# Feed-forward weights rounded from a transposed copy, in two attention stages instead of one

## The edit

The inputs now hold a transposed copy of each weight matrix beside the original (`ffn_t0`, `ffn_t1`, `ffn_t2`). The largest value of a row is still found on DVE in the original layout; the inverses of 512 rows go through HBM and come back copied to all partitions. POOL multiplies tiles of the transposed copy (two blocks of 128 rows by 512 columns) by them. The rounding constant is added and taken away by ACT twice in the first stage, and by DVE and then ACT in the second. PE's transposes and the copies from PSUM are gone. Of the 14 blocks of 512 columns, six (38 tiles, 40 searches for the largest value) are rounded in the first stage and eight (32 tiles, 28 searches) in the second. To make room, the low part of the queries and the normalised x are kept in HBM for a while, two staging tiles instead of four carry the context, and the last stage reads its weights in the new layout, the last block of 192 columns in one product instead of two.

```diff
+    q_low_dram = scratch("q_low_dram", [HD0, H0 * T], F32)
+    xnT_dram = scratch("xnT_dram", [2, P, KT // 2 * T], F32)
+    inverse_dram = scratch("inverse_dram", [NQ, P], F32)
+    q_dram = scratch("q_dram", [2, -(-FF // BANK), P, KT, BANK], BF16)
+    qd_dram = scratch("qd_dram", [P, FT, D], BF16)
...
+        class Whole:
+            def __init__(self, q, blocks, rows, turned, inverses):
+                self.q, self.blocks, self.rows, self.turned, self.inverses = q, blocks, rows, turned, inverses
+                self.tops, self.top_end, self.pairs, self.pair_start = [], [], [], []
+                for n, (z, i) in enumerate(blocks):
+                    for tile in range(4 * i, min(4 * i + 4, KT if z == 2 else FT)):
+                        self.tops += [(z, tile, part) for part in range(3 if z == 2 else 1)]
+                    self.top_end.append(len(self.tops) - 1)
+                    self.pair_start.append(len(self.pairs))
+                    self.pairs += [(n, z, i, m) for m in range((FT if z == 2 else KT) // 2)]
...
+            def dve_find_top(self, m):
+                z, tile, part = self.tops[m]
+                height = min(P, FF - tile * P) if z < 2 else P
+                cols = min(D, FF - part * D) if z == 2 else D
+                n, slot = z * FT + tile, m % len(self.rows)
+                top = w_parts[:, tile // 4, tile % 4, part:part + 1] if z == 2 else w_top[0:height, n:n + 1]
+                dve.wait_ge(*self.wf_in[slot].at(16 * (m // len(self.rows) + 1)))
+                dve.tensor_reduce(top, self.rows[slot][0:height, 0:cols], AX_X, ALU.max,
+                                  apply_absolute_value=True).then_inc(*self.q.topped.up())
...
+            def dve_scales(self, block):
+                z, i = self.blocks[block]
+                n0, count = self.row_columns(z, i)
+                top, scale, inverse = (t[:, n0:n0 + count] for t in (w_top, w_scale, w_inverse))
+                dve.wait_ge(*self.q.topped.now())
+                if z == 2:
+                    dve.tensor_reduce(top, w_parts[:, i], AX_X, ALU.max).then_inc(*s.small.up())
+                    dve.wait_ge(*s.small.now())
+                dve.tensor_scalar(scale, top, 1.0 / QMAX, 1e-8, ALU.mult, ALU.max).then_inc(*s.small.up())
+                dve.wait_ge(*s.small.now())
+                dve.reciprocal(inverse, scale).then_inc(*self.q.inverted.up())
...
+            def pool_multiply(self, r):
+                block, z, i, m = self.pairs[r]
+                width = self.width_of(z, i)
+                tile, wt_in, _, times = self.tile(r)
+                both = tile[:, 0:2 * width].rearrange("p (z n) -> p z n", z=2)
+                if m == 0:
+                    pool.wait_ge(*self.q.inverse_in.at(16 * (block + 1)))
+                pool.wait_ge(*wt_in.at(16 * (times + 1)))
+                pool.tensor_tensor(both, both,
+                                   self.inverses[block % 2][:, 0:width].unsqueeze(1).broadcast_to([P, 2, width]),
+                                   ALU.mult).then_inc(*self.q.scaled.up())
...
+            def act_shift(self, r):
+                z = self.width_of(*self.pairs[r][1:3])
+                tile = self.tile(r)[0]
+                act.wait_ge(*self.q.scaled.at(r + 1))
+                act.activation(tile[:, 0:2 * z], tile[:, 0:2 * z], ACT.Copy, bias=ROUND).then_inc(*self.q.shifted.up())
+            def act_round(self, r):
+                z = self.width_of(*self.pairs[r][1:3])
+                tile = self.tile(r)[0]
+                act.wait_ge(*self.q.shifted.at(r + 1))
+                act.activation(tile.bitcast(BF16)[:, 0:2 * z], tile[:, 0:2 * z], ACT.Copy,
+                               bias=-ROUND).then_inc(*self.q.rounded.up())
...
+            def dve_shift(self, r):
+                z = self.width_of(*self.pairs[r][1:3])
+                tile = self.tile(r)[0]
+                dve.wait_ge(*self.q.scaled.at(r + 1))
+                dve.tensor_scalar(tile[:, 0:2 * z], tile[:, 0:2 * z], ROUND, None,
+                                  ALU.add).then_inc(*self.q.shifted.up())
...
+            def sp_load_rows(self, m):
+                z, tile, part = self.tops[m]
+                height = min(P, FF - tile * P) if z < 2 else P
+                first, cols = part * D, min(D, FF - part * D) if z == 2 else D
+                slot, count = m % len(self.rows), len(self.rows)
+                if m >= count:
+                    sp.wait_ge(*self.q.topped.at(m - count + 1))
+                sp.dma_start(self.rows[slot][0:height, 0:cols],
+                             a[f"ffn_w{z}"][tile * P:tile * P + height, first:first + cols]).then_inc(
+                                 *self.wf_in[slot].up(16))
...
+                _, z, i, m = self.pairs[r]
+                tile, wt_in, spilled, times = self.tile(r)
+                width = self.width_of(z, i)
+                if times:
+                    sp.wait_ge(*spilled.at(16 * times))
+                sp.dma_start(tile[:, 0:2 * width].rearrange("p (z n) -> p z n", z=2),
+                             self.turned_place(a[f"ffn_t{z}"].rearrange("(k p) n -> p k n", p=P), z, i, m)).then_inc(
+                                 *wt_in.up(16))
...
+            def sp_spill(self, r):
+                _, z, i, m = self.pairs[r]
+                tile, _, spilled, _ = self.tile(r)
+                width = self.width_of(z, i)
+                destination = (self.turned_place(qd_dram, z, i, m) if z == 2
+                               else q_dram[z, i, :, 2 * m:2 * m + 2, 0:width])
+                sp.wait_ge(*self.q.rounded.at(r + 1))
+                sp.dma_start(destination, tile.bitcast(BF16)[:, 0:2 * width].rearrange(
+                    "p (z n) -> p z n", z=2)).then_inc(*spilled.up(16))
...
+            def sp_send_inverses(self, block):
+                n0, count = self.row_columns(*self.blocks[block])
+                sp.wait_ge(*self.q.inverted.at(block + 1))
+                sp.dma_start(inverse_dram[n0:n0 + count, :].rearrange("n p -> p n"), w_inverse[:, n0:n0 + count],
+                             allow_slow_non_contiguous=True).then_inc(*self.sent[block % 2].up(16))
+            def sp_load_inverses(self, block):
+                n0, _ = self.row_columns(*self.blocks[block])
+                width = self.width_of(*self.blocks[block])
+                sp.wait_ge(*self.sent[block % 2].at(16 * (block // 2 + 1)))
+                if block >= 2:
+                    sp.wait_ge(*self.q.scaled.at(self.pair_start[block - 1]))
+                sp.dma_start(self.inverses[block % 2][:, 0:width],
+                             inverse_dram.rearrange("n p -> (n p)")[n0 * P:n0 * P + width].partition_broadcast(P)
+                             ).then_inc(*self.q.inverse_in.up(16))
...
         def latent_stage():
             phase = ExitStack()
+            rows = [sb(phase, f"wf_rows{i}", [P, D]) for i in range(3)]
+            turned = [sb(phase, "wf_turned", [P, 2 * BANK])]
...
+            flat = xnT.rearrange("p k n -> p (k n)")
+            turned += [staged[2][:, 0:2 * BANK], flat[:, 0:2 * BANK], flat[:, 2 * BANK:4 * BANK]]
+            inverses = [staged[3][:, i * BANK:(i + 1) * BANK] for i in range(2)]
+            q_low_parts = [z[1].rearrange("p k n -> p (k n)") for z in (c_high, c_low)]
...
                 n = place[piece]
-                return staged[n % 4], stage_in[n % 4].at(16 * (n // 4 + 1))
+                return staged[tile_of[n]], stage_in[tile_of[n]].at(16 * times[n])
...
+            whole = Whole(whole_b, [(0, 0), (1, 0), (2, 0), (0, 1), (1, 1), (2, 1)], rows, turned, inverses)
+            LAG = 16
+            SLOTS = {("mm", 0, 0, 0): "find", ("mm", 0, 1, 1): "settle", ("mm", 1, 0, 0): "find",
+                     ("mm", 1, 1, 1): "settle", ("vmm", 0, 0, 0): "find", ("vmm", 0, 0, 3): "settle",
+                     ("vmm", 1, 0, 0): "find", ("vmm", 1, 0, 3): "settle"}
...
+                if n == 0 or n == LATENTS:
+                    return steps
+                slotted, slot = [], (n - 1) * len(SLOTS) // 2
+                for step in steps:
+                    if step in SLOTS:
+                        slotted.append((SLOTS[step], slot, 0, 0))
+                        slot += SLOTS[step] == "settle"
+                    slotted.append(step)
+                return slotted
...
             def act_chunk(n, half):
                 high = c_high[n % 2][:, 4 * half:4 * half + 4, :]
+                if n == 1:
+                    act.wait_ge(*b.q_low_sent.at(32))
                 if n >= 2:
                     act.wait_ge(*b.made.at(made_by[n - 2]))
-                if n < LATENTS:
-                    tile, ready = arrived("c", 2 * n + half)
-                    act.wait_ge(*ready)
-                    src = tile[:, 0:4 * CH].rearrange("p (k n) -> p k n", k=4)
-                else:
-                    src = xnT[:, 4 * half:4 * half + 4, :]
+                tile, ready = arrived("c", 2 * n + half)
```

(186 more changed lines are left out.)

168 lines of the change are left out of this document (43 added, 125 removed).

## The computation

```python
def _quant_w(W):
    ws = jnp.max(jnp.abs(W), axis=1, keepdims=True) / QMAX
    ws = jnp.maximum(ws, 1e-08)
    Wq = jnp.clip(jnp.round(W / ws), -QMAX, QMAX)
    return (Wq, ws)
...
Wgq, wsg = _quant_w(Wg)      # Wg, Wu: 2752 x 1024
Wuq, wsu = _quant_w(Wu)
gate = jnp.einsum('td,id->ti', q, Wgq) * s * wsg.T
up = jnp.einsum('td,id->ti', q, Wuq) * s * wsu.T
h = jax.nn.silu(gate) * up
q2, s2 = _quant_act(h)
Wdq, wsd = _quant_w(Wd)      # Wd: 1024 x 2752
out = jnp.einsum('ti,di->td', q2, Wdq) * s2 * wsd.T
```

## The kernel as it stood

| | |
|---|---|
| median of 3 runs | 2076.06 us (2073.72 to 2079.92) |
| the profiled execution | 2073.63 us, span 2072.3 us |
| PE busy | 1921.7 us (93%) |
| DVE busy | 1279.9 us (62%) |
| ACT busy | 859.2 us (41%) |
| POOL busy | 547.2 us (26%) |
| share of PE in the chain that ended last | 80% |

### One profiled run, no edit

How to read it: one execution, slowest core, us unless ns; L and a number is a source line. 1 busy time by engine, 2 the same in 40 slices (tenths; PEclk the granted TensorE clock), 3 DMA queues, 4 the chain that set the end, 5 groups by cost and what they waited for, 6 DMA issues and landing times.

```text
span 2072.3 us, 29643 instructions
## 1 busy us (share of the span) xinstructions
PE 1921.7 (93%) x11932; PEld 1411.5 (68%) x11932; DVE 1279.9 (62%) x1612; ACT 859.2 (41%) x1409; POOL 547.2 (26%) x264
## 2 busy tenths in 40 slices
PE   7899999999997999999999998889999999988977
PEld 5799999999996777777777886523333333376833
DVE  3444454545544788888976764757777775266465
ACT  2211111111112666666564452146776777635421
POOL 0000000000000556554520000146777777510000
PEclk9999999999998999999999998979999999999989
DMA  5533434333225756665634424723433320045052
GB/s 181 171 116 99 127 91 124 100 115 100 77 77 159 214 189 201 202 197 198 215 124 142 162 99 104 185 83 79 99 80 82 92 66 1 21 153 212 1 190 77
DMA packets 154808, 259.30 MB, mean 125 GB/s; under 512 B 36477, under 2 KB 102321, under 8 KB 147505
## 3 DMA queue, kind: packets, MB, share of 16 engines
q1 hardware_dynamic: 154673, 257.42, 41.3%
HBM read 192.39 MB, written 61.76 MB: 123 GB/s over the span
## 4 chain that ended last, share of the span: by engine, by line
PE 80%; DVE 11%; ACT 4%; issue 2%; DMA 2%; SPq 0%; POOL 0%; ACTq 0%; DVEq 0%
PE psum L490 11%; PE psum L1732 7%; PE psum L1749 5%; PE psum L473 4%; PE psum L471 4%; PE psum L472 4%; PE psum L458 4%; PE psum L295 3%; PE psum L296 3%; PE psum L297 3%; PE psum L1765 3%; DVE top L1923 3%; PE psum L831 3%; PE psum L1713 3%; PE psum L846 3%; PE psum L833 2%
## 5 line engine op out<-in xcount | busy, mean ns | idle before, releaser
L1923 DVE TENSOR_REDUCE top<-psum 128x4 f32<-128x2048 f32 (+1 forms) x146 | 294.0, 2025 | 100.1 <-PE psum L1713 99.7
L1993 POOL TENSOR_TENSOR added<-probs_f 128x1024 f32<-128x1024 f32 x126 | 299.3, 2378 | 166.2 <-ACT probs_f L1848 118.6
L1848 ACT ACTIVATE probs_f<-psum 128x512 f32<-128x512 f32 x512 | 278.5, 594 | 138.9 <-PE psum L1732 126.5
L623 DVE TENSOR_REDUCE top<-psum 128x2 f32<-128x512 f32 x272 | 186.5, 692 | 198.1 <-PE psum L458 197.9
L922 DVE TENSOR_TENSOR probs_low<-probs,probs_high 128x1024 fp32r<-128x1024 f32 x136 | 197.4, 1456 | 76.0 <-ACT probs L885 75.8
L884 ACT ACTIVATE probs_high<-psum 128x1024 fp32r<-128x1024 f32 x136 | 139.9, 1028 | 162.7 <-PE psum L833 145.5
L1732 PE MATMUL psum<-q_rows,k_rows 97*128 97x512 f32 x512 | 196.6, 459 | 2.7 <-DMA q_rows<-t_high 2.1
L1732 PEld LDWEIGHTS psum<-q_rows,k_rows 97*128 97x128 f32 x512 | 80.3, 190 | 172.3 <-ACT probs_f L1848 160.2
L471 PE MATMUL psum<-c_high,w_high 128*128 128x256 f32 (+1 forms) x672 | 190.7, 284 | 3.2 <-issue 3.2
L473 PE MATMUL psum<-c_high,w_low 128*128 128x256 f32 (+1 forms) x672 | 190.6, 284 | 0.0
L472 PE MATMUL psum<-c_low,w_high 128*128 128x256 f32 (+1 forms) x672 | 190.6, 284 | 0.0
(11 more groups left out here) (363 smaller groups left out, 3804.0 us busy)
## 6 DMA issues: line engine op xcount, KB each, us to landing
wf_rows<-in_ffn_w_dram SPq DMA_DIRECT2D x42, 512.0 KB, 4.3
staged<-in_ctxT_dram SPq DMA_DIRECT2D x32, 512.0 KB, 4.7
k_four<-k_high SPq DMA_DIRECT2D x128, 128.0 KB, 3.3
wf_rows<-in_ffn_w_dram SPq DMA_DIRECT2D x8, 1376.0 KB, 7.7
q_dram<-wf_turned SPq DMA_DIRECT2D x42, 256.0 KB, 2.3
gate_up<-q_dram SPq DMA_DIRECT2D x10, 1024.0 KB, 8.2
value_high<-v_high SPq DMA_DIRECT2D x32, 256.0 KB, 3.6
value_low<-v_low SPq DMA_DIRECT2D x32, 256.0 KB, 4.5
```

The lines of the kernel that those rows point to most:

```text
L623: dve.tensor_reduce(top0[:, r0:r0 + 2, n], psum[:, bank, :].rearrange("p (i n) -> p i n", i=2), AX_X, ALU.max).then_inc(*b.bank_read.up())
L1848: act.activation(probs[:, n % 6, half * BANK:(half + 1) * BANK], psum[:, half, :], ACT.Exp, scale=scale).then_inc(*f.exped.up())
L1923: dve.tensor_reduce(top1[:, first:end, t, chunk], psum[:, MAXIMA + first:MAXIMA + end, :], AX_X, ALU.max).then_inc(*f.max_read.up())
L1993: pool.tensor_tensor(added[pair % 4][:], probs[:, n % 6, :], probs[:, (n + 1) % 6, :], ALU.add).then_inc(*f.added.up())
```

## Expected

The prediction took PE to bound the kernel: 2076 us, less 40 for transposes, plus 6 for first-attention waits and 5 for first-stage waits and the queries' detour, less 2 in the last stage, gives 2045 us, range 2025 to 2070.

## On the chip

New time over old: 0.997, so close to no change.

The changed kernel takes 2068.81 us (median of 20 runs, 2063.81 to 2082.08) against 2075.59 us for the kernel before (20 runs): a ratio of 0.997, 95% interval 0.9957 to 0.9984. It is faster by some 7 us, where 31 us were forecast. The traces are of executions of 2066.58 us (after) and 2073.63 us (before).

The account below looks back on a forecast made before the run.

Parts of the forecast that it names:

- PE sets the pace, and the 528 transposes are on its path: First attention: 27 steps take 80 us, the chain of waits is 80% PE; 528 transposes leave this path.
- The transposes are worth 40 us: Removed PE work: 368 transposes cover 27.7 us, 75 ns each, so all 528 about 40 us.
- The engines have room for the new passes: First attention: ACT 2.35 and DVE 2.2 us per step, under PE's 2.66; keys and values: 48 us more DVE, 78 ACT, fit.
- The 2.66 us that had been forecast for a step: First attention: PE's time per step without transposes, 2.96 - 0.30 us.
- An allowance of 5 us for the first stage, with the queries' detour through HBM in it: Stage of keys and values: 5 us for PE waiting behind new searches and passes and for the queries' detour.
- Waits of 6 us in the first attention: First attention: 6 us allowed for short waits where the extra work of one step lands together.
- The last stage gains 2 us: Last stage: perhaps 2 us gained from the undivided last block.

Follow-up runs that it names:

- the first four runs: Changed kernel with rows ahead of panels, 2059.3 us; with the second chunk's splits later, 2062.22 us; with both, 2047.95 us; kernel before with each transpose made twice, 2095.76 us.

## Looking back

### Why the prediction was right on what sets the pace and wrong on the gain

**The main cause.** The changed kernel keeps some 7 us of a possible 27 us because of two waits at the starts of the two stages, neither of them work on PE. With both taken away, by nothing but the order of loads and of two splits, the kernel takes 2047.95 us instead of 2068.81 us (the kernel before 2075.2 us beside it); 2045 us had been forecast. Alone, the order of loads brings it to 2059.3 us, and the later splits to 2062.22 us.

That 2047.95 us comes so close to the forecast is partly luck. The transposes had been put some 6 us too high; of the 6 us allowed for the first attention and the 5 us for the first stage, some 4 and 1 us are used in the trace without the two long waits; and 3 us of slower products, told below, were not foreseen.

**PE sets the pace, and the 528 transposes are on its path: right.** With both waits gone, the 136 steps of the first attention take 395.8 us, against 426.0 us before: 30.2 us less, more than the kernel's whole gain of 27 us.

**The transposes are worth 40 us: the term was too large.** Dividing the group's busy time by the records in it gave 75 ns for one; that time runs to the modelled end of the last transpose (0.62 us for eight), when the next product has long begun. In the timeline eight of them hold PE for 0.43 us, and the first product after them takes 0.31 instead of 0.23 us: 0.51 us for eight, some 34 us for 528. The steps say the same: 3.29 us with a group of eight, 2.76 us without. In the stage their removal brought 30.2 us, as waits for DVE grew from 11.5 to 14.0 us. The record of one transpose says 220 ns, four times the 54 ns at which they follow each other: they overlap. The Trainium skill (TensorE: Matmul & The Clock Gate, Part 4: PE-mode transpose) gives about 275 ns for the duration of a 128x128 bf16 transpose in one kernel's context; an estimate from that page would be 528 x 275 ns = 145 us, and the measured 54 ns in a row decide against using it as a price here.

**The engines have room for the new passes: right.** In the stage of keys and values 40 searches and 76 passes cost PE nothing that can be seen: from an early product to the last one the stage takes 550 us with and without them. In the first attention the steps run at 2.77 us in mid-stage, the time of their twelve products alone, and with the two long waits gone all extra waits for DVE come to 2.5 us. The 2.66 us that had been forecast for a step were too low: they came from counting 27 steps in 80 us, 2.96 us each, where steps of 3.29 and 2.76 us in turn make 3.02 us, and from 0.30 us of transposes a step instead of 0.26 us.

**An allowance of 5 us for the first stage, with the queries' detour through HBM in it: the step that failed first.** The allowance was for small delays spread over the stage. What came was one wait: the split of the second chunk stood in ACT's program ahead of the first key copy and had to wait 12.1 us for the queries' low part to leave for HBM; PE stood still for 5.2 us and then ran at half clock (granted clock 0.50 from 90 to 96 us), products of 256 columns 0.21 us apart where 0.12 us is usual. From the stage's first product of the context to its end the loss is 6.9 us, and 8.3 us to the first split of the first attention. Moving the split behind the second key copy cut the longest wait for a key copy to 0.4 us.

**Waits of 6 us in the first attention: the step that failed second.** Its steady state was looked at and its first step was not. The change also turned the order of two loads: 2.3 MB of panels, needed 120 steps later, are asked for ahead of the first weight rows. The first search, at step 0, held DVE for 12.5 us, the splits waited behind it, and PE for 10.0 us. In the whole stage PE's waits for DVE came to 22.2 us instead of 11.5 us, and the half clock after the long one to some 2 us more: about 13 us where 6 had been allowed. With the rows asked for first, DVE's wait was 1.5 us and the 136 steps 8.2 us shorter. Both orders could be read in the programs of the two kernels.

**The last stage gains 2 us: about right.** From its first product to the end of the span it takes 80.9 us against 82.5 us.

**Not in the prediction at all.** The first output projection and the start of the causal attention lost 3 us because 96 bytes of a new tile moved the addresses of later tiles: products of 512 columns went from 227 to 235 ns, and back to 227 ns when that tile was put elsewhere. The kernel's own time did not show it (2048.12 against 2047.95 us, runs of one kernel spread over some 10 us).

**Left open.** From the first transposes of the causal attention to the first product of the last stage the trace after is 2.8 us longer. That stretch took 769.2 to 777.7 us in the traces of before, after and the first four runs, the one of the kernel before with more transposes included, so it need not be the change's. Which of the moved tiles makes the products slower wasn't tried.

### What to carry to other kernels

When work moves off the critical engine, read the first step of each stage as carefully as its steady state: find the first instruction on each engine that waits for a transfer, what stands behind it in that engine's program, and what was asked for ahead of it in the queue. Two changes of order were worth three times the gain that the change had without them. And price a short pipelined instruction by the distance between the instructions on either side of a group, not by its record, and remember that adding such work fills waits while taking it away does not.

### What the runs showed of the hardware

**The address of a tile changes the rate of products at the same clock.** 96 bytes more ahead of the operands: 235 instead of 227 ns per 512-column product, granted clock 1.00 in both; with the 96 bytes elsewhere 227 ns. The cause behind it isn't known from these runs.

**A wait of PE costs more than its length.** After the wait of 10.0 us in the changed kernel the stretch from 680 to 700 us had a granted clock of 0.74, and ten products, most of them 0.43 us apart (1.2 GHz), ran before the rate of 0.23 us (2.4 GHz) came back, about 2 us on top:

```profile
694.04 0.63 PE L1050 MATMUL psum<-probs_high,value_high 128*128 128x512 f32 x1
694.47 0.63 PE L1051 MATMUL psum<-probs_low,value_high 128*128 128x512 f32 x1
...
697.44 0.40 PE L1050 MATMUL psum<-probs_high,value_high 128*128 128x512 f32 x1
697.67 0.40 PE L1051 MATMUL psum<-probs_low,value_high 128*128 128x512 f32 x1
```

**A multiplication on POOL can hold up a copy on DVE.** Two DVE copies, 0.68 us each by the median, took 3.49 us while POOL multiplied a tile; the timelines of DVE and POOL in the changed kernel:

```profile
785.00 3.49 DVE L1125 COPY inverse<-inverse 32x1024 f32<-32x1024 f32 x2
...
788.53 1.22 DVE L1127 TENSOR_TENSOR raw<-raw,inverse 96x1024 f32<-96x1024 f32 x1
```

```profile
785.10 2.85 POOL L422 TENSOR_TENSOR wf_turned_c<-wf_turned_c,wf_inverse_c 128x1024 f32<-128x1024 f32 x1 [5.73 <-DMA wf_turned_c<-in_ffn_t_dram]
```

The copies end 0.5 us after POOL does. The same shows once in the kernel before (a copy of 2.05 us) and once with both moves (1.89 us), each ending 0.5 to 0.6 us after a POOL instruction that had begun ahead of it; where the rows came first no pair met POOL so, and every copy took 0.68 to 0.69 us. The Trainium skill (GPSIMD Engine Reference, Specifications) says that POOL's interfaces to SBUF are shared with VectorE and contended when VectorE runs in a 2-port performance mode or has two SBUF inputs. The traces agree that there is contention, 2.1 us for the pair shown; whether the copy ran in such a mode no trace shows.
